# Ternary quantising in one comparison and one fused operation, and projection weights loaded two steps at a time

### What is the reference?

```python
def _bitlinear(x, w_latent):
    scale = clip(mean(abs(w_latent), axis=1, keepdims=True), 1e-05, None)
    tern = clip(round(w_latent / scale), -1.0, 1.0)
    return x @ (tern * scale).T          # straight-through form left out
def _L0_ffn_ref(x, fast_b, w_fc, w_proj, u, v, gate):
    h = _bitlinear(x, w_fc) + gate * (x @ v.T @ fast_b.T @ u.T)
    r = maximum(h, 0.0)
    return _bitlinear(r * r, w_proj)
x = x + _L0_attn_ref(_layernorm(x), ...)   # linear attention, then a GELU MLP 1024-4096-1024
x = x + _L0_ffn_ref(_layernorm(x), ...)    # w_fc 4096x1024, w_proj 1024x4096
```

### What does the change do?

The two comparisons and the subtraction that make the ternary values become one comparison (w > t) and one scalar_tensor_tensor, (w < -t) - (w > t). That gives the negated values, so the scales that are applied later (of the ReLU, of ps_y's eviction, and of u) are negated too, once, after the quantising. The weights of the second product are loaded in pairs of steps: one DMA of 256 KB into a buffer of twice the size, two such buffers, in the space that spill_fc's buffers take.

```diff
@@ -129,6 +129,8 @@
         kv_s = en(nc.sbuf_tensor("kv_s", [128, 512], F32))
         kvp = en(nc.sbuf_tensor("kvp", [128, 512], F32))
         sc_fc = en(nc.sbuf_tensor("sc_fc", [128, NF], F32))
+        scn_fc = en(nc.sbuf_tensor("scn_fc", [128, NF], F32))
+        scn_pj = en(nc.sbuf_tensor("scn_pj", [128, ND], F32))
         gs_fc = en(nc.sbuf_tensor("gs_fc", [128, NF], F32))
         sc_pj = en(nc.sbuf_tensor("sc_pj", [128, ND], F32))
         vT_s = en(nc.sbuf_tensor("vT_s", [128, ND * 16], F32))
@@ -1388,12 +1390,12 @@
                     b.inc(v.tensor_scalar(thr_s[:, 1:2], sc_fc[:, si:si + 1], -0.5,
                                           None, ALU.mult), "v", 1)
                     b.wait(v, "v")
-                    v.tensor_scalar(ab_s, wb_, thr_s[:, 0:1], None, ALU.is_gt)
-                    b.inc(v.tensor_scalar(bb_s, wb_, thr_s[:, 1:2], None, ALU.is_lt),
+                    b.inc(v.tensor_scalar(ab_s, wb_, thr_s[:, 0:1], None, ALU.is_gt),
                           "v", 1)
                     b.wait(v, "v")
-                    b.inc(v.tensor_sub(tern4[:, 0:1024].bitcast(BF16)[:, 0:1024],
-                                       ab_s, bb_s), "v", 1)
+                    b.inc(v.scalar_tensor_tensor(
+                        tern4[:, 0:1024].bitcast(BF16)[:, 0:1024],
+                        wb_, thr_s[:, 1:2], ab_s, ALU.is_lt, ALU.subtract), "v", 1)
                 block.vector(_)
                 vv = b.cnt["v"]
 
@@ -1461,13 +1463,13 @@
                     for q in range(4):
                         cols = slice(q * 1024, (q + 1) * 1024)
                         b.wait(v, "v")
-                        v.tensor_scalar(ab_s, ttf4[:, cols], thr_s[:, 0:1], None,
-                                        ALU.is_gt)
-                        b.inc(v.tensor_scalar(bb_s, ttf4[:, cols], thr_s[:, 1:2], None,
-                                              ALU.is_lt), "v", 1)
+                        b.inc(v.tensor_scalar(ab_s, ttf4[:, cols], thr_s[:, 0:1],
+                                              None, ALU.is_gt), "v", 1)
                         b.wait(v, "v")
-                        b.inc(v.tensor_sub(tern16[:, q * 1024:(q + 1) * 1024],
-                                           ab_s, bb_s), "v", 1)
+                        b.inc(v.scalar_tensor_tensor(
+                            tern16[:, q * 1024:(q + 1) * 1024],
+                            ttf4[:, cols], thr_s[:, 1:2], ab_s,
+                            ALU.is_lt, ALU.subtract), "v", 1)
                 block.vector(_)
                 vv = b.cnt["v"]
                 tern16 = tern4[:, 0:2048].bitcast(BF16)
@@ -1519,6 +1521,13 @@
                 b.wait(v, "v")
                 b.inc(v.tensor_scalar(gs_fc[:], gs_fc[:], gate_b[:, 0:1], None,
                                       ALU.mult), "v", 1)
+                b.wait(v, "v")
+                b.inc(v.tensor_scalar(gs_fc[:], gs_fc[:], -1.0, None, ALU.mult),
+                      "v", 1)
+                b.wait(v, "v")
+                v.tensor_scalar(scn_fc[:], sc_fc[:], -1.0, None, ALU.mult)
+                b.inc(v.tensor_scalar(scn_pj[:], sc_pj[:], -1.0, None, ALU.mult),
+                      "v", 1)
             block.vector(_)
         v_prep = b.cnt["v"]
         if phases < 8:
@@ -1541,7 +1550,7 @@
             z1tmp = P8[:, 6144:6656]
             WFb = WF[:].bitcast(BF16)
             fcb = [WFb[:, 0:1024], WFb[:, 1024:2048]]
-            pjb = [WFb[:, 0:512], WFb[:, 512:1024]]
+            pjb2 = [WFb[:, 0:1024], WFb[:, 1024:2048]]
             VPb = VP[:].bitcast(BF16)
             vp_h, vp_l = VPb[:, 0:128], VPb[:, 128:256]
 
@@ -1713,7 +1722,7 @@
                             b.wait(sc, "s")
                             src = ps_h2[:, (i % 2) * 512:(i % 2) * 512 + 512]
                             b.inc(sc.activation(bcz[:, 0:512], src, AF.Relu,
-                                                scale=sc_fc[:, i:i + 1]), "s", 1)
+                                                scale=scn_fc[:, i:i + 1]), "s", 1)
                             b.wait(sc, "s")
                             b.inc(sc.activation(ps_h2[:, 1024:1536], bcz[:, 0:512],
                                                 AF.Square), "s", 1)
@@ -1742,18 +1751,24 @@
                         t_half0 = b.cnt["t"]
                         v_half0 = b.cnt["v"]
                         t_pj = [t_half0, t_half0]
+                        ldv = 0
                         for i in range(NF):
-                            ws_ = t_pj[i % 2]
-
-                            def _(sy, half=half, i=i, ws_=ws_, s_rrd=s_rrd):
-                                b.wait(sy, "t", ws_)
-                                if half == 0 and i < 2:
-                                    b.wait(sy, "s", s_rrd)
-                                b.dma(sy, "ld", 
-                                    out=pjb[i % 2].rearrange("p (jj c) -> p jj c", jj=4),
-                                    in_=spj_d[half, i].transpose([1, 0, 2]))
-                            block.sync(_)
-                            ldv = b.cnt["ld"]
+                            if i % 2 == 0:
+                                par = (i // 2) % 2
+
+                                def _(sy, half=half, i=i, par=par, ws_=t_pj[par],
+                                      s_rrd=s_rrd):
+                                    b.wait(sy, "t", ws_)
+                                    if half == 0 and i < 4:
+                                        b.wait(sy, "s", s_rrd)
+                                    src2 = spj_d[half, i:i + 2] \
+                                        .rearrange("i2 jj p c -> (i2 jj) p c") \
+                                        .transpose([1, 0, 2])
+                                    b.dma(sy, "ld",
+                                          out=pjb2[par].rearrange("p (m c) -> p m c", m=8),
+                                          in_=src2)
+                                block.sync(_)
+                                ldv = b.cnt["ld"]
 
                             def _(t, i=i, ldv=ldv, s_rrd=s_rrd, v_half0=v_half0,
                                   v_rrd=v_rrd):
@@ -1763,17 +1778,19 @@
                                 b.wait(t, "v", v_half0)
                                 rrh = Bbf8[:, i * 1024:i * 1024 + 512]
                                 rrl = Bbf8[:, i * 1024 + 512:i * 1024 + 1024]
+                                buf = pjb2[(i // 2) % 2]
+                                off = (i % 2) * 512
                                 last = None
                                 for jj in range(4):
                                     for pi, mm in enumerate((rrh, rrl)):
                                         last = t.matmul(
                                             ps_y[:, jj * 512:(jj + 1) * 512],
-                                            pjb[i % 2][:, jj * 128:(jj + 1) * 128],
+                                            buf[:, off + jj * 128:off + (jj + 1) * 128],
                                             mm, start=(i == 0 and pi == 0),
                                             stop=(i == NF - 1 and pi == 1))
                                 b.inc(last, "t", 1)
                             block.tensor(_)
-                            t_pj[i % 2] = b.cnt["t"]
+                            t_pj[(i // 2) % 2] = b.cnt["t"]
                         t_y = b.cnt["t"]
 
                         for jj in range(4):
@@ -1785,7 +1802,7 @@
                                 b.inc(v.scalar_tensor_tensor(
                                     yTg[:, j * 512:(j + 1) * 512],
                                     ps_y[:, jj * 512:(jj + 1) * 512],
-                                    sc_pj[:, j:j + 1],
+                                    scn_pj[:, j:j + 1],
                                     A_c(j)[:, g * GS:(g + 1) * GS],
                                     ALU.mult, ALU.add), "v", 1)
                             block.vector(_)
```

### What did one profiled run look like?

How to read it: one execution, slowest core, us unless ns; L and a number is a source line. 1 busy time by engine, 2 the same in 40 slices (tenths; PEclk the granted TensorE clock), 3 DMA queues, 4 the chain that set the end, 5 groups by cost and what they waited for, 6 DMA issues and landing times.

```text
span 6302.9 us, 49465 instructions; the slowest of 8 cores (6242.2 to 6302.9 us)
## 1 busy us (share of the span) xinstructions
PE 3864.6 (61%) x16008; PEld 1609.8 (26%) x16008; DVE 1613.6 (26%) x2032; ACT 1075.9 (17%) x1151; POOL 169.3 (3%) x228
## 2 busy tenths in 40 slices
PE   1005885664773995995995995100015859778696
PEld 1002332321321441441441440000001323223232
DVE  2443333454104202202202201233233122031220
ACT  2000221230010301301301302221102305032040
POOL 0131000000000000000000000000000000000000
PEclk9998877885996996996996997555557989989899
DMA  2583000000001431431431430112221212212122
GB/s 95 160 236 104 1 1 30 1 1 7 20 0 30 91 102 35 97 99 36 94 101 38 93 97 0 48 65 65 75 65 29 53 46 52 52 49 51 47 54 56
DMA packets 649506, 374.35 MB, mean 59 GB/s; under 512 B 549328, under 2 KB 582304, under 8 KB 648240
## 3 DMA queue, kind: packets, MB, share of 16 engines
q1 hardware_dynamic: 629296, 304.07, 18.1%
q0 software_dynamic: 19968, 67.12, 3.4%
HBM read 312.39 MB, written 58.72 MB: 59 GB/s over the span
## 4 chain that ended last, share of the span: by engine, by line
PE 56%; DMA 17%; DVE 15%; issue 7%; ACT 4%; DVEq 1%; SPq 0%; ACTq 0%; POOLq 0%; POOL 0%
PE ps_h L1161 11%; PE ps_p L1223 11%; PE ps_h L1698 7%; PE ps_y L1769 5%; DMA ph8w<-spill_pj 4%; PE ps_v L488 4%; PE ps_k L488 3%; PE ps_wo L909 3%; PE ps_h L1701 2%; DMA ph<-x 2%; PE ps_q L488 2%; DMA spill_w1p<-phwp 2%; DMA strB<-wfc 2%; DMA spill_w2p<-phwp 2%; DMA spill_pj<-strB 2%
## 5 line engine op out<-in xcount | busy, mean ns | idle before, releaser
L1161 PE MATMUL ps_h<-ph 128*128 128x512 bf16 x3072 | 681.7, 383 | 43.5 <-DVE ph L1123 35.3
L1223 PE MATMUL ps_p<-strB,ph 128*128 128x512 bf16 x3072 | 670.8, 382 | 31.7 <-DMA ph<-spill_w2p 31.7
L1769 PE MATMUL ps_y<-strB,ph8w 128*128 128x512 bf16 x2048 | 488.9, 389 | 182.7 <-DMA ph8w<-spill_pj 158.1
L488 PE MATMUL ps_v<-ph1w,ph1zp 128*128 128x512 bf16 x768 | 224.1, 467 | 430.0 <-DVE ph1zp L478 430.0
L1698 PE MATMUL ps_h<-ph,ph8w 128*128 128x512 bf16 x2048 | 473.4, 385 | 14.4 <-DMA ph8w<-spill_fc 14.4
L1161 PEld LDWEIGHTS ps_h<-ph 128*128 128x128 bf16 x3072 | 297.5, 98 | 427.2 <-issue 90.1
L1223 PEld LDWEIGHTS ps_p<-strB,ph 128*128 128x128 bf16 x3072 | 302.0, 98 | 400.6 <-issue 43.1
L1715 ACT ACT_TABLE_LOAD x128 | 164.2, 1283 | 1068.5 <-PE ps_h L1701 1023.4
L1769 PEld LDWEIGHTS ps_y<-strB,ph8w 128*128 128x128 bf16 x2048 | 189.8, 99 | 483.1 <-issue 303.0
L1177 ACT ACT_TABLE_LOAD x128 | 164.2, 1283 | 728.1 <-PE ps_h L1161 728.1
L1698 PEld LDWEIGHTS ps_h<-ph,ph8w 128*128 128x128 bf16 x2048 | 192.1, 99 | 330.5 <-issue 124.2
(11 more groups left out here) (206 smaller groups left out, 3598.3 us busy)
## 6 DMA issues: line engine op xcount, KB each, us to landing
ph<-spill_w1p SPq DMA_DIRECT2D x256, 256.0 KB
ph<-spill_w2p SPq DMA_DIRECT2D x256, 256.0 KB
ph8w<-spill_fc SPq DMA_DIRECT2D x128, 256.0 KB
ph8w<-spill_pj SPq DMA_DIRECT2D x256, 128.0 KB
ph<-x SPq DMA_DIRECT2D x32, 512.0 KB
phwp<-w1t SPq DMA_DIRECT2D x32, 512.0 KB
spill_w1p<-phwp POOLq DMA_DIRECT2D x64, 256.0 KB, 3.9
phwp<-w SPq DMA_DIRECT2D x32, 512.0 KB
```

The lines of the kernel that those rows point to most:

```text
L488: last = t.matmul(ps[:, cols], zz[:, k * 128:(k + 1) * 128], ww.rearrange("p (k w) -> p k w", k=ND)[:, k, cols], start=(pi == 0 and k == 0 ...
L1161: last = t.matmul(dst, ww[:, k * 128:(k + 1) * 128], aa[:, k, :], start=(pi == 0 and k == 0), stop=(pi == 2 and k == ND - 1))
L1223: last = t.matmul(ps_p2[:, n * 512:(n + 1) * 512], ww[:, n * 128:(n + 1) * 128], mm, start=(i == 0 and pi == 0), stop=False)
L1769: last = t.matmul(ps_y[:, jj * 512:(jj + 1) * 512], pjb[i % 2][:, jj * 128:(jj + 1) * 128], mm, start=(i == 0 and pi == 0), stop=(i == NF ...
```

### What were the times without the change?

| What | Value |
|---|---|
| median of 2 runs | 6294.35 us (6270.94 and 6317.75) |
| the profiled execution: time, span | 6304.46 us, 6302.9 us |
| spans of the 8 cores | 6242.2 to 6302.9 us |
| PE busy / DVE busy / ACT busy | 3864.6 / 1613.6 / 1075.9 us (61 / 26 / 17% of the span) |
| chain that ended last | PE 56%, DMA 17%, DVE 15%, issue 7%, ACT 4% |
| DMA of spill_pj in that chain | 4% of the span |
| granted TensorE clock, mean of the span; 4970 to 5140 us (first group's ps_y) | 0.825; 0.96 |
| second comparison, L1392: mean; start to start with L1391 | 748 ns; 0.67 us |

### Did it help?

The edit saved 2.6% of the run time.

| | before | changed |
|---|---|---|
| median of the runs | 6268.28 us (10 runs, 6262.38 to 6474.61) | 6127.08 us (11 runs, 6107.98 to 6422.76) |
| ratio to before | 1 | 0.9742, 95% interval 0.9712 to 0.9771 |
| the profiled execution: time | 6304.46 us | 6107.59 us |
| its spans, 8 cores | 6242.2 to 6302.9 us | 6081.3 to 6106.0 us |
| quantising stage, cores 0 to 3, median | 825.0 us | 786.6 us |

The quantising stage is counted from the first store of spill_fc to the first load of it, the last MLP's from there to the end of the span.

A forecast was written before the change was run, and what follows sets the result against it. The prediction took the quantising ring without slack and ps_y's waits for two-buffer reloads as bounds: 6294 - 39 (quantising) - 134 (pairs) + 6 (first loads) = about 6127 us, said as 6130, range 6075 to 6195 us.

The forecast's parts named there:

- the sum: Whole kernel: 6294 - 39 - 134 + 6 = about 6127 us, given as 6130 us.
- The quantising: Quantising stage, a ring without overlap or slack: one fused operation replaces comparison and subtraction, saving about 0.61 us, 64 times: 39 us.
- a ring without slack: Quantising stage: a strip's load waits until the strip before is copied out, nothing overlaps, so all 39 us show.
- The step from a 128x512 row to 128x1024: Quantising on DVE: fused operation put 52 ns above the 1225 ns subtraction, as at 128x512 (744 against 692), near 1.28 us.
- The gain per pair: ps_y: a pair of steps goes from about 4.9 to 3.85 us, 1.05 saved, 128 times: 134 us.
- The longer first loads of the halves: ps_y: each half's first load, twice as long, gives back about 0.8 us, 8 times: 6 us.
- The clock: PE in ps_y: already at 0.96, so it adds nothing.
- The work of a pair: ps_y: 3.75 us of matmul work per buffer with pairs; one step's eight matmuls last 1.89 us.
- The reload of 256 KB: ps_y: taken as 3.9 us under load, from spill_fc's four cold starts of 3.6 us each.
- The strongest way to end slower: 256 KB reload takes twice 3.0 us, fused operation 2.6 us: 6360 us; chance of slower by over 2%: 0.03.

### Why was the prediction right?

Forecast were 6130 us in a range of 6075 to 6195, faster by over 2%; measured were 6127.08 us, ratio 0.9742 (0.9712 to 0.9771). That the sum, 6127, met the time so closely is luck: it started from 6294 us, and the kernel before later had a median of 6268.28. What was right is the saving, 167 us in the sum and 162 by the ratio (144 to 181). The main cause is the last projection (ps_y). There, a weight buffer was reloaded only when its matmuls were over. Before, a reload of 128 KB took 2.96 us and had to be covered by the 1.89 us of the other buffer's eight matmuls; loading two steps at once gives it 16 matmuls. That took the wait for these loads from 160.4 us to 50.9 on core 1, ps_y from 670.1 us to 537.4, and the last MLP's stage from 1485.0 us to 1353.4 (cores 0 to 3). With the pairs alone, the quantising left as it was, that stage took 1352.1 us.

- The quantising, forecast 39 us: right. It was read as a ring without slack in which a fused operation of about 1.28 us replaces 0.67 us of a second comparison and a subtraction of 1.225. The fused operation took 1.285 us, the piece became 0.60 us shorter, and the stage went from 825.0 us to 786.6. With the fused quantising alone it went to 789.6. The step from a 128x512 row to 128x1024, subtraction plus the same 52 ns, held within 8 ns. The Trainium skill's page VectorE: DVE Perf Modes has for an fp32 tensor_tensor add (N + 151) / 0.96 ns, in its section on the TRN2 errata, which for N = 1024 makes 1224 ns, an estimate; the subtraction's 1225 in this trace agrees.
- The gain per pair, forecast 1.05 us, 128 times: right. Without the waits at the starts of the halves, core 1 took (670.1 - 36.2) / 128 = 4.95 us a pair before and (537.4 - 42.7) / 128 = 3.86 after, 1.09 less. The forecast had 4.9 and 3.85. The starts counted here are 5.82, 6.28, 5.87 and 6.00 us and four of 3.05 before, and 6.74, 6.58, 6.76, 6.83, 3.77, 3.79, 3.74 and 4.46 after.
- The longer first loads of the halves, forecast to give back 6 us: right, 42.7 - 36.2 = 6.5.
- The clock, said to add nothing: right. In the steady part of the first half the granted clock was 0.99 before and 1.00 after, full speed (2.4 GHz) in both, and 48 matmuls of the changed kernel last 10.74 us, 3.58 per 16, where 16 of the old one last 3.61.
- That a pair came to 3.86 us where 3.85 were forecast is in part luck, for two terms in it were off and went against each other. The work of a pair was put at 3.75 us, twice the 1.89 of a step that ends with a stop; where nothing stopped PE, with four buffers of one step, 244 matmuls took 52.50 us, 3.44 for the 16 of a pair. And the forecast left out that a half starts slowly: its first 32 matmuls took 8.39 to 9.74 us where 32 took 7.07 later, 17 us in the eight halves. The reload of 256 KB, put at 3.9 us, held: in the steady part of the first half a pair took 3.66 us, and as a pair takes half of work and reload together with two buffers, the reload is 2 x 3.66 - 3.44 = 3.9, an estimate. So the pairs do not hide the reload, as forecast, but it outlasts the work by more than the 3.9 against 3.75 of the forecast.
- The strongest way to end slower, a 256 KB load of twice the time: it did not come; the first load of a half went from 5.82 us of idle to 6.74, 0.9 more, not 3.

What counted was the time of a reload against the matmuls that cover it, not the number of transfers. With four buffers of one step in the same space, and as many 128 KB loads as before the change, the kernel took 6075.55 us, ratio 0.9636 (0.9572 to 0.9701), and ran a half's 256 matmuls without a gap in 58.28 us. With three such buffers, three quarters of the space, it took 6066.79 us, ratio 0.9661 (0.9602 to 0.9721); there 16 matmuls cover a reload, as with pairs, yet the last MLP's stage took 1319.6 us instead of 1353.4. The times of these two kernels are not told apart.

The Trainium skill's page DMA: Bandwidth & Descriptors says in its section "Anatomy of one DMA", for transfers issued from GpSimd, that one has a fixed part near 2.0 us and a part that grows with the bytes; by its fit 128 KB would take 2.3 us and 256 KB 2.6, an estimate. These loads are issued from SyncE; 2.96 and about 3.9 us agree in that twice the bytes cost far less than twice the time, but the bytes weigh more here, 0.9 us and not 0.3. The page's "Rules for kernel authors" advise to coalesce many small transfers, those under 64 KB above all; at 128 KB, with enough buffers, the loads that were not coalesced gave the shorter time.

### What carries over to other kernels?

When an engine waits for every reload of a two-buffer ring, compare the reload's time with the work that covers it, (work + reload) / 2 a step for two buffers, and add cover until the work is the larger. Cover can come from more buffers or from larger loads; more buffers of the old size also keep the reload and the first load short, and here three of 128 KB did better than two of 256 KB. In a stage where each strip waits for the last, time taken off an operation on that path can show in full, however low its engine's share of the span is: DVE was busy for 26% of it here, and 0.60 us less in each of the 63 pieces that lie within the stage shortened it by 38 us.

### What did the runs show that was not expected?

That pairs leave so much: they brought 132 us of the last MLP's stage, and four buffers of one step 176, though most gaps that pairs leave inside a half are under 0.6 us long and put down to no DMA ("issue"). Busy and idle together, ps_y on core 1 took 537.4 us with pairs, 504.7 with three singles and 500.4 with four. Of the 37.0 us between pairs and four singles 7.1 are the starts of the halves, 21.9 the idle time inside them, and 8.0 busy time. That part shows as no gap at all: a run of 32 matmuls lasts 7.07 us, 3.54 per 16, where 16 take 3.44 in a run without a stop.

After the 6.74 us of idle at the start of the first half, TensorE ran its first matmuls at a granted clock of 0.50, 1.2 GHz, and at full speed after that. The stretches of the changed kernel on core 1 (us, busy us and count of PE, PEld, DVE, ACT and POOL, PEclk, DMA share, GB/s):

```profile
4896.60:4901.60 5.00, 5.00 (x13) 1.65 (x13) 0.00 (x0) 0.00 (x0) 0.00 (x0) 0.50 0.02 3
4902.00:4955.00 53.00, 51.24 (x233) 21.79 (x231) 0.00 (x0) 0.00 (x0) 0.00 (x0) 1.00 0.31 70
```

In those 5 us 13 matmuls start, about 0.4 us each where 0.22 is the pace later. The kernel with four buffers shows the same after its 5.87 us of idle (0.50, 12 matmuls in 5 us), so it is no part of the difference between the kernels.

The same view of the kernel before on core 1, in the steady part of its first half, has the full clock too:

```profile
4928.00:5000.00 72.00, 54.76 (x237) 21.64 (x235) 0.00 (x0) 0.00 (x0) 0.00 (x0) 0.99 0.24 55
```
